# Opening and stage passages of a four-stage transformer kernel rebuilt

**Profiler page.** One profiled execution on the slowest core, in us unless ns is written; L12 is line 12 of the kernel. 1 busy time (PEld: TensorE's weight loads), 2 busy tenths in 40 slices (PEclk: granted clock), 3 DMA queues, 4 the chain that ended last, 5 costly groups with the idle time before them and its releaser, 6 DMA issues. The chain is left out here.

```text
span 1046.8 us, 36349 instructions
## 1 busy us (share of the span) xinstructions
PE 971.6 (93%) x11842; PEld 752.8 (72%) x11842; DVE 848.1 (81%) x2410; ACT 740.6 (71%) x1646; POOL 587.6 (56%) x1234
## 2 busy tenths in 40 slices
PE   2899999999889999999889999999999789999997
PEld 1577777777678999998866677777776567767675
DVE  3688888888848998889767888888877579999997
ACT  1687877778658777776647777777777567777774
POOL 4545446453206555556866444444443268888884
PEclk9999999999859999999999999999999799999999
DMA  2330110100000000000000000000000000000000
GB/s 84 105 106 21 41 36 24 40 10 21 12 2 1 1 0 0 0 0 1 1 11 13 22 12 19 14 16 18 12 10 3 1 6 24 20 23 20 23 20 29
DMA packets 19358, 21.48 MB, mean 21 GB/s; under 512 B 3552, under 2 KB 12000, under 8 KB 19296
## 3 DMA queue, kind: packets, MB, share of 16 engines
q1 hardware_dynamic: 19296, 20.68, 6.4%
HBM read 16.48 MB, written 4.19 MB: 20 GB/s over the span
## 5 line engine op out<-in xcount | busy, mean ns | idle before, releaser
L560 ACT ACTIVATE prob_t<-bank 128x512 f32<-128x512 f32 x256 | 152.8, 597 | 128.5 <-PE bank L1046 120.0
L770 DVE TENSOR_REDUCE smax<-score 128x16 f32<-128x1024 f32 x128 | 156.7, 1224 | 59.2 <-PE score L1078 46.9
L1046 PE MATMUL bank<-const,prob 128*128 128x128 f32 x1024 | 169.5, 289 | 16.4 <-ACT prob_t L560 16.4
L1101 PEld LDWEIGHTS bank<-vb,prob_t 128*64 128x64 f32 x4096 | 134.4, 142 | 49.4 <-issue 42.7
L555 ACT ACTIVATE prob<-prob 128x512 f32<-128x512 f32 x256 | 161.2, 630 | 10.6 <-DVE prob L779 9.7
L779 DVE TENSOR_TENSOR prob<-score,smax 128x512 f32<-128x512 f32 x256 | 164.7, 685 | 1.3
L1046 PEld LDWEIGHTS bank<-const,prob 128*128 128x128 f32 x1024 | 110.5, 143 | 70.5 <-issue 60.0
L1101 PE MATMUL bank<-vb,prob_t 128*64 128x18 f32 x4096 | 147.2, 215 | 0.0
L417 POOL TENSOR_SCALAR kj<-k_sb,const 128x512 f32<-128x512 f32 x128 | 88.1, 696 | 78.1 <-issue 39.3
L617 ACT ACTIVATE eb_t<-eb,gwt 128x128 f32<-128x128 f32 x256 | 81.4, 390 | 44.2 <-POOL eb_acc L433 28.6
L383 POOL TENSOR_TENSOR a_ve<-a_mv,const 128x4 f32<-128x4 f32 x32 | 6.5, 203 | 155.7 <-DVE a_mv L772 155.7
(11 more groups left out here) (146 smaller groups left out, 2386.3 us busy)
## 6 DMA issues: line engine op xcount, KB each, us to landing
ctx_t<-in_ctx SPq DMA_DIRECT2D x32, 256.0 KB, 2.6
x_all<-in_x SPq DMA_DIRECT2D x16, 256.0 KB, 2.8
out_x<-x_all SPq DMA_DIRECT2D x64, 64.0 KB, 1.5
ew<-in_ew SPq DMA_DIRECT2D x2, 512.0 KB, 4.4
f_cw<-in_f_cw SPq DMA_DIRECT2D x1, 768.0 KB, 7.1
w_t<-in_w_attn SPq DMA_DIRECT2D x2, 256.0 KB, 4.2
f_w<-in_f_w SPq DMA_DIRECT2D x2, 256.0 KB, 5.8
eb<-in_L_ffn_eb SPq DMA_DIRECT2D x1, 256.0 KB, 5.7
```

What stands on the lines that cost most here:

```text
L560: act.activation(prob_t[:, 4 * half:4 * half + 4, :].rearrange("p i q -> p (i q)"), bank[PT], ACT.Copy).then_inc(s["p_copied"], 1)
L770: dve.tensor_reduce(smax[:].rearrange("p (r h) -> p r h", r=RH), sc, AX.X, ALU.max).then_inc(s["smax_done"], 1)
L1046: return pe.transpose(dst, src, ident)
L1101: last = pe.matmul(bank[OV][q, i * 2 * VW:(i + 1) * 2 * VW], prob_t[:, i, q], vb[:, gp, v0 + b * NPAIR + i, :, :].rearrange("p h v -> p (h ...
```

**Timings so far.**

- median of 3 runs: 1048.54 us (1046.0 to 1049.79)
- profiled execution: time, span: 1048.61 us, 1046.8 us
- TensorE busy: 971.6 us (93%)
- VectorE busy: 848.1 us (81%)
- ScalarE busy: 740.6 us (71%)
- GpSimd busy: 587.6 us (56%)
- 100 to 200 us (attention 0): TensorE, VectorE, ScalarE busy: 97.57, 86.72, 79.73 us
- 820 to 840 us: the same: 13.32, 7.50, 8.71 of 20 us, granted clock 0.62

**Computes.**

```python
x = x + tanh(g_xattn[0]) * attn0(layernorm(x), ctx)        # 16 heads of 8, softmax over 64 keys, Wq Wk Wv Wo
x = x + tanh(g_ffn[0])   * experts(layernorm(x))           # 4 experts 128->256->128, relu; per token a gate:
                                                           # softmax over the top k, k from a small network
x = x + tanh(g_xattn[1]) * attn1(layernorm(x), ctx, mask)  # as attn0, keys masked
x = x + tanh(g_ffn[1])   * ffn(layernorm(x))
# ffn: bit_linear 128->512 (x quantised to 8 bits per row, weights to -1, 0, 1), depthwise conv of
# 3 taps along the positions, silu, bit_linear 512->128
```

**Change tried.** Opening: the first group of x, the constants and the weights of layer 0 are loaded first, each under a semaphore of its own; the first two groups have a front of their own that uses other PSUM banks. Passages: weight sums, splits, masks, statistics and normalisations are hung on the last 4 to 16 tiles of an attention (`before` and the new `beside`, which puts work inside a step); the first products of the next stage stand between the last products of the old one in written-out tails. In the passage from experts to attention 1 the leading steps of attention 1 move into the last expert group. What is computed is the same.

```diff
 # SyncE
+load_x(0, 0)
+load(const[:], a["const"], "const_in")
+load(w_t[:, 0, :, :], a["w_attn"][0], "w0_in")
+load_ctx(0, 0, 0)
+load(b_col[:], a["b_attn"], "b_in")
+load_x(1, 1)
...
 # GpSimd
+def first_groups():
+    group_rstd(0, 0)
+    pool.wait_ge(s["k_ready"], G)
+    for h in range(JH):
+        expand_k(0, h)
+    group_rstd(G, 1)
+    for j in range(2):
+        normalise_pair(G, G, j)
-run_tiles(pool, attention(0), 8, 0, before={T - 2: lambda: lead_in(experts, -3, -2, NG)}, **TILES8)
+first_groups()
+pool.wait_ge(s["setup_v"], 1)
+run_tiles(pool, attention(0), 8, 0, first=0, before={
+    T - 8: lambda: lead_in(experts, -3, -3, NG), T - 7: lambda: lead_in(experts, -2, -2, NG)}, **TILES8)
...
+lead_in(ffn, -4, -3)
+tap_lower()
+run_tiles(pool, ffn, 4, 2, lo=4, first=-2, body=4)
 # ScalarE
+def attention0_tail():
+    n = T - 1
+    exponentials(n, n % 2, 1)
+    copy_mx(1, 1)
+    exp_gate(0)
+    copy_p(n, 0)
+    copy_o(0, n - 2)
+    relu(0, 0, 2, bank[2])
+    copy_p(n, 1)
+    normalise(2, 0)
...
-run_tiles(act, attention(0), 5, 3, before={
-    T - 1: experts_start,
-    T: lambda: (scale_wo(1), lead_in(experts, -1, -1, NG))}, **TILES8)
+run_tiles(act, attention(0, {
+    T - 7: lambda: normalise(0, 0, (0, 1)), T - 6: lambda: normalise(0, 0, (2, 3)),
+    T - 5: lambda: copy_mx(0, 0), T - 3: lambda: normalise(1, 1, (0, 1)),
+    T - 2: lambda: (normalise(1, 1, (2, 3)), relu(0, 0, 0, bank[FRONT]))}), 5, 0, first=0, before={
+    T - 8: lambda: scale_wo(1), T - 5: lambda: split_weights(0), T - 4: lambda: split_weights(1)}, **TILES8)
+attention0_tail()
...
+run_tiles(act, attention1, 5, 0, first=0, before={
+    T - 8: lambda: copy_tap(0), T - 7: lambda: copy_tap(1), T - 5: lambda: (copy_tap(2), normalise_tile(0)),
+    T - 4: lambda: (clear_edges(), normalise_tile(1)), T - 3: lambda: (quantise(0, 0), normalise_tile(2)),
+    T - 2: lambda: (quantise(1, 1), normalise_tile(3)), T - 1: copy_w2}, **TILES8)
+attention1_tail()
 # VectorE
-run_tiles(dve, attention(0), 12, 4, before={
-    T - 3: experts_start, T - 2: weight_sums, T - 1: weight_scales, T + 1: experts_lead}, **TILES8)
+run_tiles(dve, attention(0), 12, 0, first=-4, before={
+    0: first_bias,
+    T - 16: lambda: scale_bo(1), T - 15: masks, T - 14: thresholds,
+    T - 12: lambda: group_stats(0, 0), T - 11: lambda: means(0),
+    T - 10: lambda: group_stats(1, 1), T - 9: lambda: means(1),
+    T - 8: lambda: weight_sum(0, f_w1[:]), T - 7: lambda: weight_sum(1, f_w2[:].rearrange("p c d -> p (c d)")),
+    T - 6: lambda: group_stats(2, 0), T - 5: lambda: means(2),
+    T - 4: lambda: split_weights(0), T - 3: lambda: split_mx(0, 0),
+    T - 2: lambda: (gate_logits(0), weight_scales()), T - 1: lambda: gate_compare(0)}, **TILES8)
+attention0_tail()
...
 # TensorE
+def first_group_front():
+    pe.wait_ge(s["w0_in"], 16)
+    pe.wait_ge(ctx_ld[0], 16)
+    project_k(0, 0, bank[FRONT])
+    for j in range(G):
+        pe.wait_ge(s["a_xn_ready"], j + 1)
+        last = tr(bank[PT][:, j * P:(j + 1) * P], a_xn[:, j, :])
+    last.then_inc(s["xn_tr"], G)
+    pe.wait_ge(s["xn_copied"], G)
+    project_q(0, bank[OW])
+def beside_first_scores():
+    project_v(0, 0, bank[OV])
+    pe.wait_ge(s["a_xn_ready"], 2 * G)
+    pe.wait_ge(s["k_ready"], G)
+    for j in range(G):
+        last = tr(bank[FRONT][:, j * P:(j + 1) * P], a_xn[:, j, :])
+    last.then_inc(s["xn_tr"], G)
+def attention0_tail():
+    n = T - 1
+    pe.wait_ge(s["sub_done"], 2 * T)
+    hidden(0, 0, 1, bank[1])
+    values(n - 1, (n - 1) % 8)
+    transpose_p(n, n % 8, 0)
+    transpose_o(n - 2, n - 2)
+    hidden(0, 0, 2, bank[2])
+    transpose_p(n, n % 8, 1)
+    project_o(0, n - 2)
+    hidden(0, 0, 3, bank[3])
+    values(n, n % 8)
+    transpose_o(n - 1, n - 1)
+    pe.wait_ge(s["ew1_lo_done"], 2)
+    hidden(0, 0, 4, bank[0])
+    project_o(0, n - 1)
+    hidden(0, 0, 5, bank[1])
+    transpose_o(n, n)
+    hidden(0, 0, 6, bank[2])
+    project_o(0, n)
+    hidden(0, 0, 7, bank[3])
-run_tiles(pe, attention(0), 5, 3, before={T - 1: weight_means, T: experts_lead}, **TILES8)
+first_group_front()
+run_tiles(pe, attention(0, {
+    0: beside_first_scores,
+    T - 5: first_group, T - 3: first_gate, T - 2: first_hidden, T - 1: second_group}), 5, 0, first=0, **TILES8)
+attention0_tail()
 pe.wait_ge(s["x_attn"], T)
-run_tiles(pe, experts, 1, 0, T=NG, first=0)
-attention1_lead()
+run_tiles(pe, experts, 1, 0, T=NG, first=1)
...
+def attention1_tail():     # the nine products of tiles 0 and 1 of the last stage, tap by tap,
+    conv_tap(0, 0)          # between the values, transposes and projections of the last tiles
+    values(n - 1, (n - 1) % 8)
+    transpose_p(n, n % 8, 0)
+    transpose_o(n - 2, n - 2)
+    conv_tap(0, 1)
...
```

More of the change, by code:

```diff
@@ L461, in experts @@
                     step(m_nr[:, 1 - par, :], m_nm[:, 1 - par, :], m_rs[:, 1 - par, :], ALU.mult)
+                if has(0) and not has(1):
+                    lead_in(attention1, -4, -1, mod=8)
                 if has(0):
@@ new lines, in copy_p, with copy_o @@
+            def copy_p(n, half):
+                wait(act, "pv_mm", n)
+                wait(act, "p_tr", 2 * n + half + 1)
+                act.activation(prob_t[:, 4 * half:4 * half + 4, :].rearrange("p i q -> p (i q)"),
+                               bank[PT], ACT.Copy).then_inc(s["p_copied"], 1)
+            def copy_o(L, n):
+                wait(act, "o_tr", n + 1)
+                wait(act, "wo_mm", n)
+                act.activation(o_t[:].rearrange("p (s b) -> p b s", b=BT),
+                               bank[OW][:, 0:P].rearrange("p (b s) -> p b s", b=BT),
+                               ACT.Identity, bias=b_col[:, L, 2:3])\
+                    .then_inc(s["o_copied"], 1)
@@ L548, in step, with copy_v, attention @@
+            def copy_v(gp, src):
+                for h in range(2):
+                    p = slice(h * S, (h + 1) * S)
+                    act.activation(vb[p, gp, :, h, 0:HD], src[p].rearrange("p (g v) -> p g v", v=HD), ACT.Copy)\
+                        .then_inc(s["v_ready"], G // 2)
+            def attention(L, beside=()):
+                beside = dict(beside)
                 def step(t, k, has):
@@ L600, in step @@
                         wait(act, "pv_mm", f - G)
-                        for h in range(2):
-                            p = slice(h * S, (h + 1) * S)
-                            act.activation(vb[p, 1 - gpar, :, h, 0:HD],
-                                           bank[FRONT][p].rearrange("p (g v) -> p g v", v=HD), ACT.Copy)\
-                                .then_inc(s["v_ready"], G // 2)
-                return step
+                        copy_v(1 - gpar, bank[FRONT])
+                    if isinstance(t, int) and t in beside:
+                        beside[t]()
@@ new lines, in attention, with bias_products, relu @@
+                return step
+            def bias_products(g, gp, j):
+                t = G * g + j
+                wait(act, "gate_done", g + 1)
+                wait(act, "eb_v", 2 * (t - 2) + 1)
+                for e in range(E):
+                    act.activation(eb_t[:, j % 2, e, :], eb2[:, e * P:(e + 1) * P], ACT.Copy,
+                                   scale=gwt[:, gp, j, e:e + 1]).then_inc(s["eb_mult"], 1)
+            def relu(u, par, c, src):
+                wait(act, "hid_mm", EC * u + c + 1)
+                if c == 0:
+                    wait(act, "y_mm", G * (u - 1))
+                act.activation(hid[par][:, c, :], src, ACT.Relu, bias=eb1[:, c:c + 1]).then_inc(s["relu_a"], 1)
@@ L664, in _ @@
-            attention1 = attention(1)
-            act.wait_ge(s["vb_set"], 3)
-            run_tiles(act, attention(0), 5, 3, before={
-                T - 1: experts_start,
-                T: lambda: (scale_wo(1), lead_in(experts, -1, -1, NG))}, **TILES8)
-            run_tiles(act, experts, 2, 1, T=NG, first=0)
-            lead_in(attention1, -5, -1, mod=8)
+                    copy_mx(u + 1, o)
+                if has(2):
+                    normalise(u + 2, par)
+                last = has(0) and not has(1)
@@ new lines, in experts @@
+                if last:
+                    lead_in(attention1, -5, -5, mod=8)
+                if has(0):
+                    relu(u, par, 4, bank[0])
+                    relu(u, par, 5, bank[1])
+                if last:
+                    lead_in(attention1, -4, -4, mod=8)
+                if has(0):
+                    bias_products(u, par, 0)
+                    relu(u, par, 6, bank[2])
+                if last:
+                    lead_in(attention1, -3, -3, mod=8)
+                if has(0):
+                    bias_products(u, par, 1)
@@ new lines, in _, with silu, quantise @@
+            run_tiles(act, experts, 2, 1, T=NG, first=1)
+            lead_in(attention1, -1, -1, mod=8)
+            def silu(t, par):
+                wait(act, "hpre_done", t + 1)
+                wait(act, "q2_ready", t - 1)
```

(201 more changed lines are left out.)

712 lines of the change are left out of this document (361 added, 351 removed).

**Effect.** Faster: a run takes 4.1% less time than it did.

| | before | after |
|---|---|---|
| median | 1048.53 us (4 runs, 1046.0 to 1049.79) | 1005.09 us (4 runs, 1000.35 to 1012.0) |
| profiled execution: time, span | 1048.61 us, 1046.8 us | 1009.39 us, 1007.6 us |

The ratio is 0.9593 (95% interval 0.9561 to 0.9625): 43.4 us faster by the medians, 39.2 us by the profiled executions. The times after are spread over 12 us, those before over 4. In what follows, "half clock" is a granted clock of 0.50 in the rows, 1.2 of 2.4 GHz.

The account below looks back on a forecast made before the run. TensorE was taken to bound the steady parts, and chains of dependent small steps the places where the change acts. Sum: 1048.5 - 12 - 14 - 3 - 12 + 6 = 1013.5 us, range 1003 to 1030.

Parts of the forecast that it names:

- Opening, 12 us forecast: Start of the kernel: first x group loaded at once, no wait for all set-up; second tile's scores from 33.12 to near 21.
- Into the experts, 14 us: Attention 0 to experts, 28.0 us: shrinks towards the last tile's chain of 12 to 13 us; gain 14 us.
- into the last stage, 12 us: Attention 1 to the last stage, 27.5 us: by the same argument as into the experts about 15; gain 12 us.
- The clock should hold: Passage into the experts: the first group's eight hidden products, about 6 us, fill the chain's waits, so the clock stays full.
- Into attention 1, 3 us: Experts to attention 1: products between the last experts' products wait 1.70 us and little elsewhere; gain 3 us.
- Cost, 6 us for set-up beside full tiles: Tiles now holding statistics, weight splits and copies, with VectorE some 87% busy and ScalarE 80%: charge of 6 us.
- The way to the other side: Last sixteen tiles of each attention stretch over a microsecond each, half clock through the passages; near 1056 us, chance of slower 0.03.

**Why the prediction was right, and where its sum was off.**

The forecast was 1013.5 us, range 1003 to 1030; measured were 1005.1 us. The main cause of the gain is the one forecast: at the opening and between stages the kernel stood in chains of dependent small steps, with set-up and the next stage's first products queued behind them, and the change takes both out of the chain. With the old opening put back the fastest run was 12.0 us slower (1012.39 against 1000.35). In the two long passages, 28.0 and 27.5 us before and 13.3 and 15.0 after, unused products that kept the clock full in the kernel before brought only 28.0 to 23.4 and 27.5 to 22.7 us. The other 10.1 and 7.6 us are order, or at least 7.8 and 4.8 us, if the unused products cost time wherever the trace does not show that they were free. The rest of these two gains is the clock, which the new order lets stand.

- **Opening, 12 us forecast: 12.0.** The second tile's scores moved from 33.12 to 21.16 us. The forecast had the first scores at about 13 us and the second tile near 21; they came at 13.63 and 21.16. The reason that it gave for the second, GpSimd normalising the second group only behind its masked keys, is a small part of it: TensorE waited for GpSimd 0.53 us, until 17.23, and then 0.84 for ScalarE. In the rest of the 7.5 us between the two scores it was busy (6.16 us), at the durations of half clock: sixteen score products took 1.16 us, and 0.69 from the third tile on. So the number of this step was right partly by luck. In the changed kernel with the experts' products put last, which has the same opening, these scores came at 19.78 us and took 0.69.
- **Into the experts, 14 us: 14.7, and into the last stage, 12 us: 12.5.** Right in size and in mechanism: the passage shrinks to about the last tile's own chain, with the new products in its waits. "The clock should hold" held inside the passages of the profiled execution (0.61 and 0.69 before, 1.00 and 1.00 after) and is part of weaving's worth. It is not sure: in the changed kernel with eight unused products in one wait of TensorE near the end of attention 0 (one gap filled), a half clock that had begun at 769 us, ahead of the passage into the last stage, lasted until 803, and the woven passage took 18.7 us. With the new products put behind the last projection again, and the set-up left spread, the passages took 19.3 and 21.6 us at clocks of 0.82 and 0.76. Charging the missing clock in full (3.5 and 5.2 us), I estimate at least 2.5 and 1.3 us for the products' own time, and at most 7.6 and 6.3 us for the set-up moved out of the tail (23.4 to 15.8, 22.7 to 16.4). The full charge overstates the clock: for the kernel before it gives 10.9 and 8.5 us, where the kernel with its clock held was only 4.6 and 4.9 us shorter. How order's worth divides between the set-up and the products' place stays open.
- **Into attention 1, 3 us: 4.5.** The term was mis-sized. It counted the one wait of 1.70 us and called the rest little; TensorE's timeline before also has waits of 1.39, 1.80 and 0.80 us ahead of the first three tiles' scores, 5.7 us in all, and 1.48 us are left after. This passage was read from the two traces alone; no run isolates it. A longer wait ahead of this passage stands in both kernels: 2.48 us for VectorE, until 504.58 us before and 482.00 after, with a short fall to half clock behind it.
- **Cost, 6 us for set-up beside full tiles: the step that failed.** VectorE and ScalarE were said to have too little room. They had enough: with the set-up in them and at full clock, the last four tiles took 17.2 us, both with the first experts' products put last and with one gap filled; in the kernel before they took 20.2 at a clock of 0.78, and 18.9 with unused products that held the clock there. The tiles further ahead, which carry set-up only after the change, took 234.4 us in both kernels, and attention 1 from its fourth to its last tile 260.6 and 260.8. The profiled execution does show 24.4 us in these tiles, but at a mean clock of 0.65. The loss is the clock, and only in some executions: fastest and slowest run after are 11.7 us apart at mean clocks of 0.992 and 0.980 (the second fastest, 1000.79 us, has 0.996).
- **The way to the other side** (the added work stretches the last tiles, gaps there take the clock to half and hold it there through the passages, 1056 us) named a real mechanism and overpriced it. The clock fell at 260 us, after a stretch in which TensorE waited 0.34 and 1.04 us for ScalarE. In this execution it was back at about 277 us, ahead of the last scores at 280; with one gap filled, in the other passage, it did stay down for 12 of 18.7 us. Even that execution took 1013.22 us. The slowest of the changed kernel's own took 1012.0.

The waits in the passage into attention 1 in the kernel before, and the second tile's scores in the changed kernel with the experts' products put last:

```profile
545.77 0.39 PE L1070 MATMUL score<-neg_mask,ident 64*128 64x256 bf16 x4 [1.39 <-POOL kj L417]
549.64 0.39 PE L1070 MATMUL score<-neg_mask,ident 64*128 64x256 bf16 x4 [1.80 <-DVE prob L779]
553.50 0.39 PE L1070 MATMUL score<-neg_mask,ident 64*128 64x256 bf16 x4 [0.80 <-DVE prob L779]
...
19.78 0.69 PE L1353 MATMUL score<-kj,q_sb 32*64 32x256 f32 x16
```

That the spread is the clock was tested: with unused products in the waits at the ends of both attentions, five runs of the changed kernel lay between 1001.99 and 1003.54 us. They ran on another chip than those with one gap filled, which leaves the chip as an untested rival for the steadiness. With one gap filled alone they still ran from 1000.52 to 1013.72 us, the half clock of the profiled one now at 769 to 803 us. Which execution it falls in, and why, stays open.

The Trainium skill, "TensorE: Matmul & The Clock Gate", part 1, calls the half clock the default that activity releases, with two levels only, and says that the slow start of a kernel varies from run to run. These traces agree: stretches that lie in one level read 0.50 or 1.00, and of two kernels with the same opening one took 1.16 us for the second tile's score products and the other 0.69. They vary beyond the start too: the same four tiles with nearly the same waits ran at 0.65 on average in one execution and at 1.00 in another.

**What to carry to other kernels.**

Between two stages, write the order out by hand: do the next stage's set-up in the steady tiles before, even beside engines that look 87% busy, and stand its first independent products in the waits of the old stage's last chain. Price it by the stretch from the last old mark to the first new steady one; here 13.3 and 15.0 us remained, about the chain of the last tile. Look at the thinned tiles just ahead of the passage too: when a stage's front work ended here, TensorE started to wait in every tile, and a half clock there took back 7 us in one profiled execution (24.4 us for 17.2).

**What the hardware showed that was not expected.**

The clock fell although TensorE had been 73% busy in the five microseconds before and its longest wait in them was 1.04 us; the windows and the two waits of the kernel after:

```profile
255.00:260.00 5.00, 3.64 (x63) 2.67 (x62) 4.34 (x12) 4.52 (x10) 1.50 (x4) 1.00 0.16 56
260.00:265.00 5.00, 4.99 (x57) 3.98 (x58) 2.62 (x5) 3.25 (x7) 0.14 (x1) 0.50 0.00 0
...
258.35 0.63 PE L1276 MATMUL bank<-const,m_xn 128*128 128x128 f32 x4 [0.34 <-ACT m_xn L681]
260.01 1.09 PE L1276 MATMUL bank<-const,prob 128*128 128x128 f32 x4 [1.04 <-ACT prob_t L581]
```

At half clock TensorE can look fully busy (4.99 of 5.00 us), so its busy share alone hides the loss; the clock column shows it. The column does not show it at the opening: it reads 1.00 there in both kernels, while the second tile's score products take 1.16 us, as long as at half clock later, and 0.69 at full. There the durations tell, and the rows count that stretch as full clock.

Unused products in such waits went with steadiness (a spread of 1.6 us for 12) but hardly paid in the median, 1003.06 against 1005.09 us. In the kernel before, where the clock fell in the profile in both passages, they alone were worth 12.5 us.

The last tiles hold the same eight transposes of the exponentials as the steady ones, which keep the full clock (1.00 from 21 to 255 us in the changed kernel); what else lets it fall in the last tiles no run here isolates.
